# A four-stage transformer block: key-value product first, weight preparation on ScalarE, no zero products

**Profiler page.** How to read it: one execution, slowest core, us unless ns; L and a number is a source line. 1 busy time by engine, 2 the same in 40 slices (tenths; PEclk the granted TensorE clock), 3 DMA queues, 4 the chain that set the end, 5 groups by cost and what they waited for, 6 DMA issues and landing times.

```text
span 390.0 us, 5355 instructions; the slowest of 8 cores (385.9 to 390.0 us)
## 1 busy us (share of the span) xinstructions
PE 313.7 (80%) x1852; PEld 215.6 (55%) x1852; DVE 241.4 (62%) x620; ACT 160.8 (41%) x246; POOL 129.2 (33%) x366
## 2 busy tenths in 40 slices
PE   1747287629969788899997888999888898879995
PEld 1334143323434557756666575667567655568883
DVE  2489954668914767898556758984688462064322
ACT  2301015421281583423586535174654525622331
POOL 7003486410272872112481760326241101420000
PEclk9968559975556999998998999999999999899999
DMA  6998001000000000000000000000000000000000
GB/s 174 303 343 292 5 0 28 0 0 2 2 0 2 2 1 0 3 0 0 2 2 0 28 3 0 2 1 3 0 2 27 2 0 0 2 0 29 0 2 27
DMA packets 5964, 12.51 MB, mean 32 GB/s; under 512 B 1265, under 2 KB 4785, under 8 KB 5426
## 3 DMA queue, kind: packets, MB, share of 16 engines
q1 hardware_dynamic: 5938, 12.18, 9.9%
HBM read 11.13 MB, written 1.05 MB: 31 GB/s over the span
## 4 chain that ended last, share of the span: by engine, by line
PE 52%; DVE 25%; POOL 10%; issue 7%; ACT 4%; DMA 1%; SPq 0%; DVEq 0%; POOLq 0%; ACTq 0%
PE up L825 12%; PE down L834 12%; PE b L619 5%; DVE prod_sb L1220 3%; PE f L726 3%; PE b L601 2%; DVE q_pad L1379 2%; PE b L637 2%; POOL st L1007 2%; PE f L728 2%; DVE xacc L1455 2%; PE f L766 2%; PE b L660 2%; PE a L669 2%; PE a L704 1%
## 5 line engine op out<-in xcount | busy, mean ns | idle before, releaser
L825 PE MATMUL up<-y_t,moe_sb 128*128 128x256 f32 x288 | 72.6, 397 | 1.3 <-ACT relu_sb L959 1.3
L834 PE MATMUL down<-moe_sb,relu_sb 128*128 128x256 f32 x288 | 69.8, 385 | 3.5 <-DVE xacc L1455 3.5
L825 PEld LDWEIGHTS up<-y_t,moe_sb 128*128 128x128 f32 x288 | 54.7, 196 | 11.0 <-ACT relu_sb L959 1.7
L834 PEld LDWEIGHTS down<-moe_sb,relu_sb 128*128 128x128 f32 x288 | 52.9, 190 | 13.7 <-issue 7.1
L959 ACT ACTIVATE relu_sb<-up 128x512 f32<-128x512 f32 x36 | 21.4, 595 | 72.4 <-PE up L825 72.4
L1455 DVE SCALAR_TENSOR_TENSOR xacc<-down,gate,xacc 128x256 f32<-128x256 f32 x64 | 27.9, 477 | 34.7 <-PE down L834 34.7
L1099 POOL TENSOR_SCALAR_AFFINE_SELECT probs<-probs 128x256 f32<-128x256 f32 (+1 forms) x48 | 23.6, 510 | 55.6 <-ACT probs L850 54.6
L1379 DVE TENSOR_REDUCE q_pad<-b 128x2 f16<-128x512 f32 (+1 forms) x48 | 31.6, 693 | 5.9 <-PE b L619 5.5
L850 ACT ACTIVATE probs<-b 128x512 f32<-128x512 f32 x48 | 25.9, 592 | 9.5 <-PE b L619 9.2
L1022 POOL TENSOR_TENSOR nyq_prod<-nyq 64x16 f32<-64x16 f32 x8 | 2.3, 282 | 69.1 <-ACT nyq L898 68.7
L961 ACT ACTIVATE relu_sb<-relu_sb 128x512 f32<-128x512 f32 x36 | 22.7, 630 | 1.2
(11 more groups left out here) (185 smaller groups left out, 549.1 us busy)
## 6 DMA issues: line engine op xcount, KB each, us to landing
moe_sb<-in_moe_t SPq DMA_DIRECT2D x2, 2304.0 KB, 19.5
probs<-in_w_t SPq DMA_DIRECT2D x2, 1024.0 KB, 10.1
x_all<-in_x SPq DMA_DIRECT2D x4, 256.0 KB, 11.9
ctx_all<-in_ctx_in SPq DMA_DIRECT2D x4, 256.0 KB, 7.0
out_x<-xacc SPq DMA_DIRECT2D x4, 256.0 KB, 2.2
wkv_sb<-in_wkv_t SPq DMA_DIRECT2D x1, 512.0 KB
b_sb<-in_b SPq DMA_DIRECT2D x1, 512.0 KB, 10.8
dft_sb<-in_dft SPq DMA_DIRECT2D x1, 256.0 KB, 5.2
```

The source lines that it names most:

```text
L825: last = mm(up_ps[:, m * S:(m + 1) * S], moe1_sb[:, c, at + m * 128:at + (m + 1) * 128], y_t[:, c, u % BUFS, :], start=c == 0, stop=c == 1)
L834: last = mm(down_ps[:, t * 256:(t + 1) * 256], relu_sb[:, g % HIDDEN_BUFFERS, m, t * 128:(t + 1) * 128], moe2_sb[:, m, at:at + 256], start ...
```

**Timings so far.**

| | before |
|---|---|
| time, median of 3 runs | 395.19 us (391.73 to 399.19) |
| profiled execution: time; span of its slowest core | 391.8 us; 390.0 us |
| spans of the eight cores | 385.9 to 390.0 us |
| TensorE matmul busy | 313.7 us (80%) |
| VectorE busy | 241.4 us (62%) |
| ScalarE busy | 160.8 us (41%) |
| GpSimd busy | 129.2 us (33%) |
| mean granted TensorE clock, by core | 0.895 to 0.912 |
| chain that ended last | TensorE 52%, VectorE 25%, GpSimd 10%, issue 7%, ScalarE 4% |

**Computes.**

```python
# step 1: spectral "attention" by quaternion (Hamilton) products
s = sigmoid(norm(query)); for _ in range(10): s = 3.9 * s * (1 - s)      # logistic map, a column per row
q = query * (1 + 0.1 * (s - 0.5)) * (1 + 0.1 * wave)
Q, K, V = q @ Wq.T + bq, mem @ Wk.T + bk, mem @ Wv.T + bv
QK  = hamilton(fft(Q) * filt, fft(K) * filt)
QKV = hamilton(QK, fft(V) * filt)
x = x + tanh(g_xattn[0]) * ifft(QKV).real
# step 2: feed-forward with ternary weights
scale = 1 / clip(mean(abs(w)), 1e-5)
wq = clip(round(w * scale), -1, 1) / scale      # for w1 and w2, once
x = x + tanh(g_ffn[0]) * bitlinear(gelu(bitlinear(layernorm(x), w1, b1)), w2, b2)
# step 3: causal attention, 16 heads; step 4: gated experts (8 and one shared)
```

**Patch.**

- The product of key and value (its matrices and one Hamilton product) becomes a stage `k` of its own on VectorE, with its own result `key_value`. It runs before the query's spectrum is there. One product is left in stage `f`: the query's matrices times `key_value`.
- The last sums of that product treat real and imaginary part in one instruction: 3 instructions of 128x128 and 128x256 columns for 6 of half the width.
- The sums of absolute weights move from VectorE to ScalarE (Abs with accumulation), as do scaling with rounding, and the last subtraction; VectorE keeps one clip for each of the two weights, where it had three passes.
- The logistic map of batch 0 moves from VectorE to GpSimd, where that of the other batches was.
- The 21 `w` steps (42 matmuls of zeros) are gone.
- ORDER is new.

```diff
 ORDER = """
-a0 stats keys
-p0 ident small
-w0 spin0
-a0 ctx sig proj_kv
-w0 spin1
-a0 logistic0 logistic1 logistic2 query dft
-f0 kv_mat
-p0 wsum ternary0
-a0 proj_q
-f0 q_mat ham00
-w0 spin2 spin3 spin4
-f0 ham01
-w0 spin5
-f0 ham02 ham03 ham10 ham11 ham12 ham13
-w0 spin6 spin7
-f0 spectrum
+a0 stats
+p0 ident
+a0 sig keys
+p0 small
+a0 ctx
+p0 sums
+a0 proj_kv logistic0
+p0 wsum
+a0 logistic1 logistic2 query
+p0 round0
+k0 kv_mat
+k0 kv_re kv_im
+a0 dft proj_q
+p0 round1
 a0 nyquist
+f0 q_mat ham0 ham1 ham2 ham3 spectrum
 a1 stats
...
-f1 kv_mat
-b0 qpad query_T
-f1 q_mat ham00 ham01
-b0 max0 max1 max2
...
+b0 query_T max0 max1 max2 max3 max4 max5
+b0 shift
+k1 kv_re kv_im
+b0 exp0
+f1 q_mat ham0
+f1 ham1 ham2 ham3
...
+        def products(eng, out, left, right):
+            for k, column, row in ((0, slice(0, 4, 3), slice(0, 2)), (1, slice(1, 3), slice(2, 4))):
+                last = eng.tensor_tensor(out[:, k].rearrange("p (i j) n -> p i j n", i=2),
+                                         left[:, column].unsqueeze(2).broadcast_to([P, 2, 2, NQ]),
+                                         right[:, row].unsqueeze(1).broadcast_to([P, 2, 2, NQ]), ALU.mult)
+            return last
...
+        def key_value_step(eng, it, name, steps):
...
+            part = 0 if name == "kv_re" else 1
+            link.k = 1 if part == 0 else 4
+            products(eng, prod_kv[:, 0], key[:, 0], value[:, part])
+            link(products(eng, prod_kv[:, 1], key[:, 1], value[:, 1 - part]))
+            link(eng.tensor_tensor(prod_kv[:, 0], prod_kv[:, 0], prod_kv[:, 1], ALU.subtract if part == 0 else ALU.add))
...
             def prepare(name):
...
-                elif name.startswith("spin"):
-                    pe.wait_ge(s_still, 1)
-                    for _ in range(SPINS):
-                        mm(down_ps[:, :], still_sb[:, 0:P], still_sb[:, P:], start=True, stop=True)
...
+                elif name == "sums":
+                    act.wait_ge(s_ternary_in, 32)
+                    for n in range(2):
+                        nc.scalar.activation(unread, ternary_in[:, 2048 * n:2048 * (n + 1)], ACT.Abs,
+                                             accum_out=wsum[:, n:n + 1]).then_inc(s_sums, 1)
+                        act.wait_ge(s_sums, n + 1)
+                elif name.startswith("round"):
...
+                    nc.scalar.activation(w, w, ACT.Identity, scale=winv[:, n:n + 1], bias=magic[:, 0:1]).then_inc(s_rounded, 1)
+                elif name.startswith("ternary"):
...
-            def prepare_sums():
-                dve.wait_ge(s_ternary_in, 32)
-                v.memset(ones_sb, 1.0)
-                v.tensor_reduce(wsum[:, 0:1], ternary_in[:, 0:2048], AX.X, ALU.add, apply_absolute_value=True)
-                v.tensor_reduce(wsum[:, 1:2], ternary_in[:, 2048:4096], AX.X, ALU.add,
-                                apply_absolute_value=True).then_inc(s_prep_dve, 1)
...
-                step(v.tensor_scalar(w, w, winv[:, n:n + 1], MAGIC, ALU.mult, ALU.add), 4 + 3 * n)
-                step(v.tensor_scalar(w, w, MAGIC, 1.0, ALU.subtract, ALU.min), 5 + 3 * n)
-                step(v.tensor_scalar(dst[:, :, :].rearrange("p c n -> p (c n)"), w, -1.0, None, ALU.max), 6 + 3 * n)
+                v.tensor_scalar(w, w, MAGIC - 1.0, MAGIC + 1.0, ALU.max, ALU.min).then_inc(s_clipped, 1)
...
-            def hamilton(n, piece):
-                left, right = mat_q, mat_kv[:, :, n]
+            def hamilton(piece):
...
-                    for part in range(2):
-                        k0, k1, o = prod[:, 2 * part, 0], prod[:, 2 * part, 1], left[:, part]
-                        v.tensor_tensor(o[:, 1:4:2], k0[:, 1:3], k1[:, 0:4:3], ALU.add)
-                        v.tensor_tensor(o[:, 0], k0[:, 0], k1[:, 1], ALU.subtract)
-                        last = v.tensor_tensor(o[:, 2], k1[:, 2], k0[:, 3], ALU.subtract)
-                    link_f(last)
+                    k0, k1 = prod[:, 0:4:2, 0], prod[:, 0:4:2, 1]
+                    v.tensor_tensor(mat_q[:, :, 1:4:2], k0[:, :, 1:3], k1[:, :, 0:4:3], ALU.add)
+                    v.tensor_tensor(mat_q[:, :, 0], k0[:, :, 0], k1[:, :, 1], ALU.subtract)
+                    link_f(v.tensor_tensor(mat_q[:, :, 2], k1[:, :, 2], k0[:, :, 3], ALU.subtract))
...
-                elif name.startswith("logistic") and not first(it):
+                elif name.startswith("logistic"):
```

More of the change, by code:

```diff
@@ L26 @@
 HIDDEN_BUFFERS = 4
-SPINS = 2
 MAGIC = 1.5 * 2.0 ** 23
@@ L35 @@
 STEPS_A = {
-    "stats": [], "keys": [("keys_T", n, "act") for n in range(2)],
-    "ctx": [("dft_ctx", 0, "act")], "sig": [],
+    "stats": [], "sig": [], "keys": [("keys_T", n, "act") for n in range(2)],
+    "ctx": [("dft_ctx", 0, "act")],
     "proj_kv": [("proj_kv", 0, "dve"), ("proj_kv", 1, "act")],
@@ L44 @@
 STEPS_F = {
-    "kv_mat": [], "q_mat": [],
-    **{f"ham{n}{piece}": [] for n in range(2) for piece in range(4)}, "spectrum": [],
+    "q_mat": [],
+    **{f"ham{piece}": [] for piece in range(4)}, "spectrum": [],
     "inverse": [("inverse", 0, "dve")], "x1": [],
@@ L71 @@
 ORDER = """
-a0 stats keys
-p0 ident small
-w0 spin0
-a0 ctx sig proj_kv
-w0 spin1
-a0 logistic0 logistic1 logistic2 query dft
-f0 kv_mat
-p0 wsum ternary0
-a0 proj_q
-f0 q_mat ham00
-w0 spin2 spin3 spin4
-f0 ham01
-w0 spin5
-f0 ham02 ham03 ham10 ham11 ham12 ham13
-w0 spin6 spin7
-f0 spectrum
+a0 stats
[12 more added lines that the diff above has]
+p0 round1
 a0 nyquist
+f0 q_mat ham0 ham1 ham2 ham3 spectrum
 a1 stats
-w0 spin8 spin9
-p0 ternary1
-f0 inverse x1
+p0 clip0 clip1
+f0 inverse
+f0 x1
 a1 keys
-w0 spin10 spin11
+a1 ctx
+p0 ternary0 ternary1
 f0 centre int1
-a1 ctx sig
 f0 int1_T
-w0 spin12
+a1 sig
 f0 ffn1_0 gelu0
[L100 to L109, removed]
-b0 qstats
-f1 kv_mat
-b0 qpad query_T
-f1 q_mat ham00 ham01
-b0 max0 max1 max2
[L115 to L122, removed]
-a1 nyquist
[L124 to L128, removed]
+a1 proj_kv
+f0 amax0 ffn1_1 gelu1 amax1
+a1 logistic0 logistic1 logistic2 query dft
+f0 int2_cols int2
+k1 kv_mat
+f0 int2_T ffn2
+b0 qstats
+a1 proj_q
+b0 qpad
+a1 nyquist
+b0 query_T max0 max1 max2 max3 max4 max5
[4 more added lines that the diff above has]
+f1 ham1 ham2 ham3
+b0 exp1 exp2
+f1 spectrum
+b0 exp3 exp4
+b0 exp5
+f1 inverse
+a2 stats
+f1 x1 centre
 b0 mix
-w0 spin18
-f1 centre
-a2 stats keys
+a2 keys
 f1 int1
 b0 heads
+f1 int1_T
 a2 ctx
-f1 int1_T ffn1_0
+f1 ffn1_0
+b0 y
 a2 sig
@@ L139 @@
 a2 proj_kv
-b0 y
+f1 amax0 ffn1_1
+b0 moe
 a2 logistic0
[L142 to L145, removed]
+k2 kv_mat kv_re
 f1 gelu1 amax1
-a2 logistic2
 e0 up0
-f1 int2_cols
 b0 logits
[L151 to L155, removed]
+a2 logistic1 logistic2 query
+e0 up1 rank down0
+a2 dft
+f1 int2_cols int2
+e0 gates up2
 f1 int2_T
+k2 kv_im
 a2 proj_q
 f1 ffn2
-f2 kv_mat
-e0 up2
 b1 qstats
-f2 q_mat
 e0 down1
 b1 qpad
+f2 q_mat ham0
 e0 up3 down2
-f2 ham00 ham01
+a2 nyquist
 b1 query_T
 e0 up4
-b1 max0
-f2 ham02
-b1 max1
+b1 max0 max1
+f2 ham1
 e0 down3
 b1 max2
-f2 ham03
-a2 nyquist
+e0 up5
 b1 max3
-f2 ham10
-e0 up5
 b1 max4
-f2 ham11
+f2 ham2
 b1 max5
-f2 ham12 ham13 spectrum
 e0 down4
+f2 ham3 spectrum
 b1 shift
@@ L186 @@
 b1 exp0
-f2 inverse x1
+f2 inverse x1 centre
 b1 exp1
-f2 centre
 e0 down5
+f2 int1
 b1 exp2
 e0 up7
-f2 int1
 b1 exp3
 e0 down6
-b1 exp4 exp5
-a3 stats
+b1 exp4
 f2 int1_T
 e0 up8
-f2 ffn1_0 gelu0 amax0
+b1 exp5
+f2 ffn1_0
+a3 stats
+e0 down7
+f2 gelu0 amax0
 b1 mix
-e0 down7
 f2 ffn1_1
@@ L209 @@
 a3 sig proj_kv
-f2 int2 int2_T
-b1 y moe
+f2 int2
+b1 y
+f2 int2_T
+b1 moe
+k3 kv_mat
 f2 ffn2
-f3 kv_mat
-e1 up0
 b1 logits
 b2 qstats
-a3 logistic0 logistic1 logistic2 query
-e1 up1
+k3 kv_re
+a3 logistic0 logistic1
+e1 up0 up1
+a3 logistic2 query
 b2 qpad
@@ L221 @@
 a3 dft
-e1 gates
+k3 kv_im
 b2 query_T
@@ L225 @@
 b2 max0
-e1 up2
-f3 q_mat
+e1 gates up2 down1
 b2 max1
+e1 up3
+b2 max2 max3
+b2 max4 max5
 a3 nyquist
[L230 to L239, removed]
+f3 q_mat ham0 ham1
+b2 shift
 e1 down2
-b2 shift
+b2 exp0
 e1 up4
-b2 exp0
-f3 ham11 ham12 ham13 spectrum
+f3 ham2
+b2 exp1
+f3 ham3 spectrum
 e1 down3
-b2 exp1
-e1 up5
 b2 exp2
@@ L251 @@
 f3 centre
+e1 up5
+b2 exp4
 e1 down4
+b2 exp5
 f3 int1
[L254 to L257, removed]
+e1 up6 down5
 f3 int1_T
@@ L261 @@
 b2 heads
-e1 down6
-f3 gelu0 amax0
-b2 y
-f3 ffn1_1
-e1 up8 down7
+e1 up7 down6
+b2 y
+f3 gelu0 amax0 ffn1_1
+e1 up8
 b2 moe
-f3 gelu1 amax1 int2_cols
+e1 down7
+f3 gelu1
+f3 amax1
 b2 logits
+f3 int2_cols
 e1 down8
@@ L286 @@
 e2 up5
-b3 max4 max5 shift
+b3 max4 max5
+b3 shift
 e2 down4
-b3 exp0 exp1
+b3 exp0
 e2 up6
+b3 exp1
+e2 down5
 b3 exp2
-e2 down5
-b3 exp3 exp4 exp5
+b3 exp3
+b3 exp4
+b3 exp5
 e2 up7
-b3 mix heads
+b3 mix
+b3 heads
 e2 down6 up8
@@ L302 @@
 b3 logits
-e3 up1 rank down0 gates up2 down1 up3 down2 up4 down3 up5 down4 up6 down5 up7 down6 up8 down7 down8
+e3 up1 rank down0 gates up2 down1
+e3 up3 down2 up4 down3 up5 down4 up6 down5 up7 down6 up8 down7 down8
 """
@@ L395, in build @@
         powers = sb("powers", [P, 3, TILES])
```

(102 more changed lines are left out.)

34 lines of the change are left out of this document (16 added, 18 removed).

**Forecast.** The prediction took VectorE to bound the first 50 us, and TensorE to be about 90% busy from 150 us on. Its sum was 395 - 8 (inverse transform) - 3 (zero products) = 384 us, range 375 to 393 us.

**After the run.** Run time went up by 1.1%.

| | before | after |
|---|---|---|
| ratio to before | 1 | 1.0108 (95%: 1.0078 to 1.0138) |
| profiled execution: time; span of its slowest core | 391.8 us; 390.0 us | 396.35 us; 394.3 us |
| spans of the eight cores | 385.9 to 390.0 us | 391.2 to 394.3 us |
| VectorE busy | 241.4 us | 232.8 us |
| ScalarE busy | 160.8 us | 172.4 us |

The account below looks back on a forecast made before the run.

Parts of the forecast that it names:

- Two transforms at half clock put the eviction near 29 us: 4 us gained.: Batch 0's query projection: starting near 22 us as before, it would be evicted near 29 us instead of 33.09, gaining 4 us.
- One Hamilton product less behind the query: 5.6 us.: Batch 0, VectorE after the query's projection: one Hamilton product left instead of two, so 5.6 us more go.
- GpSimd's Nyquist products give back 2 us.: Batch 0, before the inverse transform: GpSimd's Nyquist products end about last and give back some 2 us of the gain.
- 8 us gained at the inverse transform.: Batch 0's inverse transform should start near 38.5 us instead of 46.30 us, 8 us earlier.
- So whatever the first batch gains there should reach the end.: TensorE is about 90% busy with the experts from 150 us on, so batch 0's gain, 8 us, should reach the end.
- they no longer put a product ahead of the row maxima: Batches 1 to 3 on VectorE: total work hardly changes, but no product precedes the row maxima; no size given.
- The zero products cost 3 us on the path.: TensorE's 42 zero products, 16 us, mostly fill idle time; 3 us counted on the path between 65 and 140 us.
- strongest way to the other side: Without zero products, TensorE's clock before 60 to 80 us at 0.50: up to 10 us longer; with batch 0 gaining 4, 398 us.

**Why the prediction was wrong.**

The main cause of the outcome is where the new order puts three steps: the first query behind the scales of the ternary weights, ScalarE's last pass over these weights behind its wait for batch 1's context, and all of batch 1's key-value product behind the row maxima. With those three places changed, and not one instruction taken out, the kernel took 387.6 us (median of 4 runs, beside 391.3 us for the kernel before), where the changed kernel takes 396.3 us and the kernel before 391.9 us. The lower clock without the zero products is the smaller part: taking only these out of the kernel before cost 2.0 us.

Point by point:

- **"Two transforms at half clock put the eviction near 29 us: 4 us gained." Missed; in the slowest core it was 0.** The prediction saw that ScalarE's sums hold the scales back, and put their end at 21 us. The weights landed at 18.5 us, the sums took until 22.5, and the query stands behind the scales in VectorE's order, so its rows came at 23.3 us (21.5 before), though GpSimd had the logistic map ready at 17.9 us. The transform and the projection took 3.75 us each, and the last part of the query's projection was evicted at 33 us, as before. The step was also too short: the prediction had 7 us from the query's rows to the eviction, and with the handovers between the engines it took 9.9. In the core that started earliest the projection took 1.97 us at the full clock and was evicted at 30.6 us. With the scales moved behind the query, the inverse transform started 3.4 us earlier: 1.5 us of that by way of the query, held up till then by a step of two tiny instructions, and the rest by GpSimd.
- **One Hamilton product less behind the query: 5.6 us. Right.** From the query's matrices to the spectrum it took 6.8 us, where it had taken 12.7: 5.9 us.
- **GpSimd's Nyquist products give back 2 us. Right in kind; 2.7 us.** The spectrum was ready at 40.0 us, GpSimd at 42.7. Its last instruction took 1.69 us instead of 0.61 while VectorE clipped 2048 columns from 41.0 us on. The Trainium skill, page "SBUF — State Buffer", section "SBUF: two separate sides", calls the port pair that these two engines share an exclusive lock, held for a whole instruction. The runs agree with that for this one instruction: with the scales moved behind the query the clips started only after it had ended (39.48 against 39.24 us), and it took 0.61 us.
- **8 us gained at the inverse transform. In the slowest core it was 3.5 us,** for the first reason. In the median of the eight cores it was 5.1 us, and in the two best the transform started at 39.2 and 39.3 us, close to the 38.5 forecast; these two still ended at 392.1 and 391.4 us, later than any core of the kernel before (390.0 us at most). So a batch 0 as forecast would not have made the kernel faster.
- **"So whatever the first batch gains there should reach the end." This step failed worst.** Of the slowest core's 3.5 us, 2.7 went at once: the quantized rows were ready at 58.3 us, but TensorE takes them only when both ternary weights are done, and ScalarE's last pass over these (3.8 us, work that VectorE had done before) stood behind its wait for TensorE's transform of batch 1's context. Moved ahead of that wait, it let the transposes start at 58.3 us instead of 61.2, and the median core gained 3.0 us. From these transposes to the normalized queries of batch 0 the changed kernel took 25.4 us, the kernel before 23.0, at a clock of 0.74 against 1.00 between 60 and 80 us. Taking only the zero products out of the kernel before brought this stretch to 25.1 us in the median core.
- **Batches 1 to 3: "they no longer put a product ahead of the row maxima", a term that the sum left out. It gained 2.2 us and then lost 3.7.** The first exponential came 21.6 us after the normalized queries instead of 23.8, but TensorE then waited 3.7 us for VectorE. In front of the maxima VectorE idles while the queries are copied, transposed and evicted; the kernel before did 8 products there. The new order left it empty for 3.3 us and put all 16 products behind the maxima, so the inverse transform of batch 1 started at 119.0 us instead of 115.9 (1.6 of these 3.1 us were lost before). Part of the wait is VectorE's own pace: the steps from the query's matrices to the spectrum took 9.6 us with GpSimd masking beside them, and 6.8 us in batch 0. With half of the key-value product in the gap it started at 114.3 us, and the ratio fell from 1.0108 to 1.0025.
- **The zero products cost 3 us on the path. Wrong in sign.** Out of the kernel before, alone, they made it 2.0 us slower, and the clock from 60 to 80 us fell from 1.00 to 0.91 (0.83 on other cores). That was the prediction's "strongest way to the other side", and its mechanism is real; but its 398 us were priced at the whole stretch falling to half clock, and the clock fell to 0.74 in the slowest core of the changed kernel. The Trainium skill, page "TensorE: Matmul & The Clock Gate", section "What's actually happening", has the clock gated by how busy TensorE has been; the fall from 1.00 to 0.91 once the zero products were out agrees with that. By the profile's busy share alone the rule does not hold: the last section has a stretch of 9.59 busy us in 10 at 0.50.

The parts don't all add to 4.2 us: they were measured in different kernels. No experiment bears on the 2.3 us that the median core loses between batch 2's inverse transform and the experts of batch 1 (38.9 us before, 41.2 after); in the kernel with all three moves this way takes 39.5 us. Open too is why the slowest core and the typical one part. With the product between the maxima the median core was 0.35 us better than the changed kernel and the slowest about 2 us worse; with zero products put back the median core was the same and the slowest again 2 us worse. The profile of the first of these shows where: from the first expert to batch 2's inverse transform three cores took 45.9 to 46.0 us and the other five 43.1 to 44.4; it doesn't show why. And the kernel with all three moves loses some of its lead on the kernel before in a way that is not explained: 5.7 us at the first expert, 2.4 us at the end of its slowest core.

**What to carry to other kernels.**

When work leaves a bounding engine, follow the first thing that waits for it on its new engine, and what stands behind that in the same queue: a two-instruction step that waits for a long one holds everything after it. A filler that looks like a cost in front of a stage can be the use of a gap; look at what the engine would do in its place before booking its removal as gain. A gain at the head of a chain is not a gain at its end until each later join (here an eviction, a row of maxima, a clock) is checked against it.

**What was not expected of the hardware.**

- A TensorE busy by the profile did not bring a full clock. From 90 to 100 us, with the maxima's masks and scores on it, the changed kernel had it busy 9.59 us of 10 at a clock of 0.50, the lower of its two levels:

```profile
90.00:100.00 10.00, 9.59 (x41) 3.30 (x39) 5.76 (x9) 1.94 (x2) 2.66 (x14) 0.50 0.01 2
```

- VectorE's products slowed while GpSimd masked the probabilities: 8 products took 3.88 us at 110 us, and 3.19 us in the run where they came 4 us earlier, against 2.77 us in the kernel before at 88 us, with GpSimd idle from 85 to 95 us. The Trainium skill, page "SBUF — State Buffer", section "SBUF: two separate sides", has the loser of the shared port pair wait for a whole instruction. Here the sum is 1.1 us on 2.8; the rows don't show which instruction waited.
